# A cross-partition maximum moved from GpSimd to TensorE and VectorE, and one weight split made to wait

**Profiler page.** The page is one execution under the profiler, slowest core; times in us unless marked ns, Lnnn a source line. Parts: engine busy times, 40 slices in busy tenths (PEclk is TensorE's granted clock), DMA queues, the critical chain, the costliest instruction groups (busy, mean ns, idle before and its releaser), DMA issues. The chain is left out here.

```text
span 395.9 us, 8666 instructions
## 1 busy us (share of the span) xinstructions
PE 372.8 (94%) x2572; PEld 339.2 (86%) x2572; DVE 257.3 (65%) x752; ACT 292.8 (74%) x553; POOL 284.2 (72%) x282
## 2 busy tenths in 40 slices
PE   7439999999999999999999999999999999997996
PEld 6138999999999999999999999999999788987996
DVE  5087877877787787777778777777875433335532
ACT  1046888898888889888888988888897725881784
POOL 2078788888888888888888888888886341675274
PEclk9957999999999999999999999999999999998999
DMA  7044433344433434544330110111000000000000
GB/s 260 0 147 147 122 103 99 117 146 146 143 121 78 119 122 146 146 133 138 86 100 20 40 40 25 35 40 40 2 1 2 0 2 2 0 3 0 2 2 13
DMA packets 21317, 28.55 MB, mean 72 GB/s; under 512 B 1443, under 2 KB 16692, under 8 KB 21300
## 3 DMA queue, kind: packets, MB, share of 16 engines
q1 hardware_dynamic: 20432, 27.73, 23.2%
q10 hardware_dynamic: 868, 0.61, 0.5%
HBM read 28.20 MB, written 0.13 MB: 72 GB/s over the span
## 5 line engine op out<-in xcount | busy, mean ns | idle before, releaser
L580 DVE TENSOR_TENSOR e_lo<-e_f,e_hi 128x512 fp32r<-128x512 f32 x98 | 68.2, 696 | 71.3 <-ACT e_hi L442 65.9
L385 POOL TENSOR_TENSOR k_rs<-k_ms,minus_half 128x8 f32<-128x8 f32 x49 | 80.9, 1650 | 33.5 <-DVE k_ms L617 33.5
L449 ACT ACTIVATE e_f<-bank,bias 128x512 f32<-128x512 f32 x98 | 66.8, 681 | 13.3 <-PE bank L834 12.7
L442 ACT ACTIVATE e_hi<-e_f 128x512 fp32r<-128x512 f32 x98 | 61.8, 630 | 1.6
L481 ACT ACTIVATE x_hl<-xh 128x382 fp32r<-128x382 f32 x49 | 25.7, 524 | 45.7 <-DVE xh L632 43.8
L389 POOL TENSOR_TENSOR kn<-k_sb,k_rs 128x512 f32<-128x512 f32 x49 | 51.2, 1046 | 6.5
L834 PE MATMUL bank<-q_hi,kT_hi 128*128 128x256 f32 x196 | 55.3, 282 | 0.3 <-DVE q_lo L610 0.3
L834 PE MATMUL bank<-q_lo,kT_hi 128*128 128x256 f32 x196 | 55.2, 282 | 0.0
L834 PE MATMUL bank<-q_hi,kT_lo 128*128 128x256 f32 x196 | 54.8, 280 | 0.2 <-DVE kT_lo L622 0.2
L849 PE MATMUL bank<-wk_hi,xT 128*128 128x256 f32 x196 | 52.2, 288 | 1.3 <-ACT xT L476 1.3
L849 PE MATMUL bank<-wk_lo,xT 128*128 128x256 f32 x196 | 51.8, 285 | 0.0
(11 more groups left out here) (177 smaller groups left out, 979.8 us busy)
## 6 DMA issues: line engine op xcount, KB each, us to landing
x_in<-in_ctx SPq DMA_DIRECT2D x49, 192.0 KB, 2.4
w<-in_L_attn_W SPq DMA_DIRECT2D x8, 1024.0 KB, 6.1
w<-in_L_ffn_W SPq DMA_DIRECT2D x8, 1024.0 KB, 6.2
w<-in_wkvT SPq DMA_DIRECT2D x1, 512.0 KB, 4.9
w<-in_wlkvT SPq DMA_DIRECT2D x1, 512.0 KB, 6.2
w<-in_wqT ACTq DMA_DIRECT2D x1, 256.0 KB, 5.1
woT<-in_woT ACTq DMA_DIRECT2D x1, 256.0 KB, 6.0
x_nat<-in_x SPq DMA_DIRECT2D x1, 128.0 KB, 2.4
```

What stands on the lines that cost most here:

```text
L385: gp.tensor_tensor(k_rs[:], k_ms[:], minus_half[:, 0:2 * H], ALU.pow).then_inc(k_rs_ready, 1)
L442: act.activation(e_hi[:, j], e_f32[:, j], ACT.Copy).then_inc(e_hi_ready, 1)
L449: act.activation(e_f32[:, j], S_BANK[j][:], ACT.Exp, bias=b).then_inc(probs_ready, 1)
L580: dve.tensor_tensor(e_lo[:, j], e_f32[:, j], e_hi[:, j].bitcast(F32), ALU.subtract).then_inc(e_split, 1)
```

**Starting point.**

| What | us |
|---|---|
| time, median of 3 | 397.76 |
| span of the profiled execution | 395.9 |
| PE / DVE / ACT / POOL busy | 372.8 / 257.3 / 292.8 / 284.2 |
| PE idle, window 14 to 20 us | all but 0.12 |
| granted TensorE clock, 14 to 20, 20 to 26, 34 to 36, 36 to 38 us | 0.87, 0.50, 0.61, 1.00 |
| granted TensorE clock, 362 to 363, 364 to 366, 367.5 to 370 us | 1.00, 0.50, 1.00 |
| first hidden matmuls, first expert layer | 1.90 |

**Computes.**

```python
def block(x, ctx, mask):                    # x 1x128x256, ctx 1x12544x192
    x = x + xattn(ctx, layernorm(x), mask)
    x = x + top1_experts(layernorm(x))      # relu(x @ W1[e] + b1[e]) @ W2[e] + b2[e], best of 8
    x = x + top2_experts(layernorm(x))      # the same form, best two of 8
    return x

def xattn(x, latents, mask):
    xn, ln = norm(x, ln_x_g, ln_x_b), norm(latents, ln_l_g, ln_l_b)
    q = ln @ Wq.T
    k, v = split(concat(xn @ Wkv.T, ln @ Wlkv.T))
    qn = rmsnorm(q, qn_g) * 64 ** -0.5
    kn = rmsnorm(k, kn_g)                   # per head
    attn = softmax(where(mask, qn @ kn.T, -max))
    return (attn @ v) @ Wo.T + bo
```

**Patch.** The all-reduce of GpSimd goes. TensorE multiplies a broadcast of the gain column by the first 64 columns of the identity, which puts the 64 gains in every partition of a PSUM bank, and VectorE takes their absolute maximum along the free axis. At the end, GpSimd's weight splits from the second of the second layer on wait for that layer's normalised rows.

```diff
@@ gpsimd
             power(1, 1)
             power(2, 1)
-            gp.wait_ge(gain_ready, 1)
-            gp.partition_all_reduce(amax[:], q_gain[:, 0:1], P, ABSMAX).then_inc(amax_ready, 1)
...
             power(4, 1)
             split_w2(2, E + 1)
             power(5, 1)
+            gp.wait_ge(xn_ready, 2)
             split_w2(E + 1, 2 * E)
@@ vector
             last.then_inc(latT_ready, 1)
+            dve.wait_ge(gain_in_psum, 1)
+            dve.tensor_reduce(amax[:], bank[4][:, 0:DH], AX_X, ALU.max, apply_absolute_value=True).then_inc(amax_ready, 1)
             dve.tensor_copy(g_col[:, 0:1], ln_x_g[:, 0:1])
@@ tensor
             last.then_inc(latT_in_psum, 1)
 
+            pe.wait_ge(gain_ready, 1)
+            pe.matmul(bank[4][:, 0:DH], q_gain[:, 0:1].broadcast_to([P, P]), ident[:, 0:DH],
+                      start=True, stop=True).then_inc(gain_in_psum, 1)
             pe.wait_ge(w_loaded["wkvT"], 16)
```

More of the change, by code:

```diff
@@ L27 @@
 AX_X = mybir.AxisListType.X
-ABSMAX = bass.bass_isa.ReduceOp.absmax
 LN_EPS = 1e-5
@@ L241, in perceiver_block @@
         gain_ready = sem("gain_ready")
+        gain_in_psum = sem("gain_in_psum")
         amax_ready = sem("amax_ready")
```

**After the run.** Faster: a run takes 3.6% less time than it did.

The changed kernel took 383.35 us (median of 4 runs, 382.81 to 383.61) against 397.36 us (median of 4) for the kernel before on the same chip: ratio 0.9642, 95% interval 0.9613 to 0.967. The profiled spans are 381.2 and 395.9 us, 14.7 us apart.

| Place in the program | before, us | after, us | earlier by |
|---|---|---|---|
| first context tile's inverse root starts on GpSimd | 20.30 | 9.21 | 11.09 |
| that tile's normalisation starts on VectorE | 21.14 | 10.34 | 10.80 |
| first key matmul starts | 26.03 | 15.52 | 10.51 |
| transposes of the second pair's keys start (clock 1.00 in both) | 39.84 | 28.68 | 11.16 |
| second expert layer's normalisation starts | 359.56 | 348.41 | 11.15 |

The account below looks back on a forecast made before the run. At the start everything hangs on GpSimd, and the loop behind is bound by TensorE, so a shift reaches the end whole. 10.2 + 1.5 + 2.6 = 14.3 us takes 397.76 to about 383.5 us, range 380.5 to 386.5.

Parts of the forecast that it names:

- the two idle stretches: Kernel start, GpSimd: idle 6.08 us before the all-reduce and 6.96 us after it, both hugging the all-reduce alone.
- The start's size: First context tile: without the all-reduce its normalisation on VectorE moves from 21.14 to about 10.9 us, 10.2 us.
- The clock in the pipeline's fill: Pipeline fill at the start: without the wait TensorE's clock may hold for part of it, 0 to 3 us, 1.5 likely.
- The late split: Second expert layer: normalisation takes 2.43 us under a GpSimd weight split; the split behind the normalised rows gives back 2.0 us.
- The hidden matmuls behind it: Second expert layer: 3.35 us at the lower clock; 2 us less waiting should keep the clock up, 1.5 us more.
- The gate under the late split: Second expert layer: the split now overlaps the gate's small VectorE operations, which may cost up to 0.9 us.
- the tail: Second expert layer: 2.0 us from the split and 1.5 from the clock, against up to 0.9 at the gate; net 2.6.

**Why the prediction was right, and the terms it mis-sized.**

**The main cause is that GpSimd's all-reduce forced two switches of its code in front of the first context tile.** The forecast was 383.5 us (380.5 to 386.5) and the kernel took 383.35. It said that the tile's inverse root stood in GpSimd's program behind the all-reduce, and that everything hung on it. With the new bound alone, and no late wait, the kernel took 385.91 us, ratio 0.9693, and the first key matmul moved from 26.03 to 15.55 us. The forecast took the two idle stretches of 6.08 and 6.96 us as the all-reduce's because they stand on its two sides, and named no mechanism. Two more kernels showed it: in the kernel before, a second all-reduce right behind the first cost 0.5 us, and the same with a 0.18 us product between them brought another 7.60 and 5.75 us and took 411.98 us, beside 397.66. In that trace a change of GpSimd's configuration stands ahead of each of the four waits. The Trainium skill, "GPSIMD Engine Reference", section "2.1 Instruction dispatch", says that the first call into freshly loaded code pays about 6 us in which the profile shows no instruction. The traces agree for the way in (5.75 to 6.21 us) and show 6.76 to 7.60 us, in five places, for the way back to ordinary instructions.

**The start's size: 10.2 us forecast, 10.8 measured** at the first tile's normalisation and 10.5 at the first key matmul. The estimate let VectorE come free at 10.9 us; it was 10.34. Of the difference, 0.50 us is luck: the tile's statistics wait for its load and started at 8.03 instead of 8.53 us, and over all seven traces, of kernels with and without the new bound, they start anywhere between these two. The forecast let the pipeline hang on that normalisation after the change too; it no longer does. In the three kernels with the new bound the normalisation starts at 10.34, 10.59 and 10.68 us, but the first key matmul at 15.52, 15.55 and 15.61, because ScalarE's first copy waits for a product of TensorE's prologue (0.67, 0.45 and 0.41 us). The new bound's own products, 0.41 us of TensorE, stand in that prologue; whether they delay it, no run shows.

**The clock in the pipeline's fill: 1.5 us forecast, 0.65 measured** (from the first key matmul to the second pair's key transposes 13.81 us before and 13.16 after). This term was sized too high. The first key matmuls do run at full speed, start to start 0.12 us instead of 0.21, but then TensorE waits 1.87 us, where before it waited 1.12, for GpSimd's split of the next rows, so the speed buys little; and the clock falls again at about 18.5 us for some three microseconds.

**The late split: 2.0 us, as forecast.** The normalisation of the second layer took 2.42 us while a GpSimd split that had started 0.07 us ahead of it ran, and 0.41 us once the split waited. The Trainium skill, "SBUF — State Buffer", section "SBUF: two separate sides", says that a VectorE operation in a 2-port mode, or with two inputs in SBUF, and a GpSimd operation share one pair of ports as an exclusive lock, which the first to start holds for its whole length. The trace agrees with the lock: the blocked normalisation ended 0.14 us after the split. In which mode the normalisation ran, no run here shows.

**The hidden matmuls behind it: 1.5 us forecast, 1.45 in the two traces** (3.35 to 1.90 us), and the four small gate products before them gave 0.18. Without the late wait, but with 20 more dummy transposes, the normalisation stayed at 2.45 us and the hidden matmuls took 1.90: what was gone is TensorE's idle time. The split itself does not slow them, as in the changed kernel it runs beside them and they take 1.90 us. The forecast treated this gain as fixed; it is not. With the bound changed and no late wait, three of six runs took 385.23 to 385.48 us at a mean clock of 0.996 and three 386.35 to 388.63 us at 0.990 to 0.982; in the profiled one of these the lower clock lasted longer than in the kernel before, and the first 32 hidden matmuls took 6.41 us against 3.82 in the changed kernel. The late wait alone, added to the kernel before, took 394.27 us, ratio 0.9912, all six runs within 0.94 us, where those of the kernel before spread over 3.2.

**The gate under the late split: up to 0.9 us of loss forecast, none seen.** This step failed. The sum had counted the 0.9 in full. The split now runs from 348.90 to 351.25 us, and the gate's maximum inside it still takes 0.17 us and its sum 0.16, as they did without the split; the reciprocal, at 351.14 us, takes 0.17, but starts too near the split's end to show anything. From logits to weights the gate took 4.22 us before (363.78 to 368.00) and 4.23 after (350.44 to 354.67). Part of this is luck. The gate's next operation, a scaling of 128x8, starts at 351.34 us, 0.09 after the split's end, and a small operation of that kind can be held: at the start of the changed kernel the one that writes the second pair's variance, of 128x2, took 0.50 us instead of 0.17 and ended 0.03 us after a GpSimd split that had started ahead of it (11.64 to 12.32 us).

The fill was overrated by 0.85 us, the tail underrated by about 1.0, and the start by 0.3. That the sum, 14.3 us, comes so near to the 14.7 between the two profiles is in part luck, as the first two errors nearly cancel; and the medians lie 14.0 us apart, so that the last tenths of the forecast's 383.5 us mean nothing.

**What to carry to other kernels.**

An instruction of GpSimd that needs other code, like the all-reduce here, can cost two switches, and its record shows neither: look at the idle time on both sides of it, put such instructions together, and keep them away from operations that others wait for. Where a fixed small reduction across partitions is wanted, a matmul against the identity and a maximum along the free axis did it here in 0.41 us of TensorE and 0.21 us of VectorE. A large GpSimd operation that becomes ready at the same moment as a short VectorE operation on the critical path is worth holding back until that one has run, even if nothing in the data asks for it.

**What the runs showed of the hardware that was not expected.**

The way back from GpSimd's reduction to an ordinary operation costs more (6.76 to 7.60 us in five places) than the way in (5.75 to 6.21 us), and both were paid again when a second all-reduce came behind an ordinary operation. While a GpSimd split ran, VectorE's normalisation of 128x256 elements was held to the split's end, but a maximum and a sum over 8 elements were not. It is not the size that decides: the operation of 128x2 elements that writes a tile's variance was held in three places of the changed kernel's start (0.38 to 0.60 us instead of 0.17, each time ending 0.02 to 0.03 us after the GpSimd operation that it met). An idle time of TensorE of some two microseconds made the clock fall in some profiles and not in others: with the slow normalisation in place, the hidden matmuls of the second layer took 1.90 us in the profile with two reductions side by side and 3.35 us in that of the kernel before. The two groups of run times of the kernel with the new bound alone (385.23 to 385.48 us and 386.35 to 388.63 us) suggest the same within one kernel.
